# Mixing product on quantised whole numbers, with scales applied at the eviction

**Profile.** One profiled execution on the slowest core, in us unless ns is written; L12 is line 12 of the kernel. 1 busy time (PEld: TensorE's weight loads), 2 busy tenths in 40 slices (PEclk: granted clock), 3 DMA queues, 4 the chain that ended last, 5 costly groups with the idle time before them and its releaser, 6 DMA issues.

```text
span 1577.6 us, 25811 instructions
## 1 busy us (share of the span) xinstructions
PE 1456.4 (92%) x7672; PEld 1239.3 (79%) x7672; DVE 953.8 (60%) x1872; ACT 592.0 (38%) x1293; POOL 827.8 (52%) x998
## 2 busy tenths in 40 slices
PE   6799698889999999999978999999999999999958
PEld 5655587678888888888867888888897989898846
DVE  7775877466656656566563555565556464646644
ACT  3565264243434334334323433333333342433311
POOL 4379254475666566555353564546464554636430
PEclk9899999999999999999999999999999999999979
DMA  4100055187778678677841655554646464655640
GB/s 153 47 1 1 14 207 154 64 265 239 256 221 263 215 249 265 214 242 247 259 145 40 211 190 172 178 181 149 217 140 219 146 219 146 198 161 179 199 149 27
DMA packets 200464, 269.87 MB, mean 171 GB/s; under 512 B 12594, under 2 KB 144050, under 8 KB 199890
## 3 DMA queue, kind: packets, MB, share of 16 engines
q1 hardware_dynamic: 200402, 269.12, 52.9%
HBM read 167.36 MB, written 101.71 MB: 171 GB/s over the span
## 4 chain that ended last, share of the span: by engine, by line
PE 78%; DVE 9%; issue 5%; POOL 3%; DMA 3%; ACT 2%; ACTq 0%; POOLq 0%; SPq 0%; DVEq 0%
PE bank L843 19%; PE bank L727 16%; PE bank L728 16%; PE bank L729 16%; PE bank L1776 3%; PE bank L1803 2%; DVE negm L1026 2%; POOL P L1417 2%; PE bank L817 1%; DMA moved<-PR 1%; PE bank L1730 1%; PE bank L1665 1%; DMA PD<-moved 1%; PE bank L1712 1%; PE bank L1727 1%
## 5 line engine op out<-in xcount | busy, mean ns | idle before, releaser
L1157 POOL TENSOR_SCALAR PR<-PR,lrec 128x768 f32<-128x768 f32 x256 | 233.1, 911 | 463.7 <-DVE lrec L1039 460.1
L843 PE MATMUL bank<-PT,V 128*128 128x256 f32 x1536 | 361.7, 386 | 25.7 <-issue 24.5
L843 PEld LDWEIGHTS bank<-PT,V 128*128 128x128 f32 x1536 | 288.8, 194 | 64.1 <-issue 28.1
L1047 DVE STREAM_TRANSPOSE PT<-PD 128x768 f32<-128x768 f32 x256 | 248.4, 971 | 41.3 <-DMA PD<-moved 39.3
L933 ACT ACTIVATE PR<-bank,nmx,qsc 128x768 f32<-128x768 f32 x128 | 127.0, 993 | 292.2 <-DVE nmx L1031 292.2
L937 ACT ACTIVATE PR<-bank,negm 128x768 f32<-128x768 f32 x128 | 115.5, 902 | 250.1 <-DVE negm L1034 250.1
L727 PE MATMUL bank<-KTh,qTh 128*128 128x512 f32 (+1 forms) x512 | 185.8, 363 | 13.1 <-ACT PR L937 5.0
L728 PE MATMUL bank<-KTl,qTh 128*128 128x512 f32 (+1 forms) x512 | 173.4, 339 | 0.0
L729 PE MATMUL bank<-KTh,qTl 128*128 128x512 f32 (+1 forms) x512 | 173.0, 338 | 0.0
L1034 DVE TENSOR_REDUCE negm<-bank 128x1 f32<-128x768 f32 x128 | 121.3, 948 | 29.9 <-PE bank L729 27.7
L1026 DVE TENSOR_REDUCE negm<-bank 128x1 f32<-128x768 f32 x128 | 121.0, 945 | 18.8 <-PE bank L729 18.6
(11 more groups left out here) (250 smaller groups left out, 3108.4 us busy)
## 6 DMA issues: line engine op xcount, KB each, us to landing
moved<-PR SPq DMA_DIRECT2D x256, 384.0 KB, 2.9
PD<-moved SPq DMA_DIRECT2D x256, 384.0 KB, 3.6
WQraw<-in_wq SPq DMA_DIRECT2D x64, 256.0 KB, 3.9
WOraw<-in_wo SPq DMA_DIRECT2D x64, 256.0 KB, 3.9
WKVraw<-in_wkv SPq DMA_DIRECT2D x16, 512.0 KB, 3.9
GUraw<-in_gu SPq DMA_DIRECT2D x8, 896.0 KB, 5.1
WDraw<-in_wd SPq DMA_DIRECT2D x7, 512.0 KB, 3.3
C2raw<-in_ctx SPq DMA_DIRECT2D x1, 2048.0 KB, 10.5
```

Of the source, the lines that this page charges most:

```text
L843: ins = pe.matmul(m[:, 0:2 * P], V[:, base + k, :], PT[:, i % 2, k, :], start=(k == 0), stop=(k == KT6 - 1))
L1047: v.transpose(dst.rearrange("p k (c j) -> p c k j", c=4), PD[:, t % 4, :].rearrange("p (c k i) -> p c k i", c=4, i=32))\
L1157: pool.tensor_scalar(PR[:, t % 4, :], PR[:, t % 4, :], lrec[:, t % 4:t % 4 + 1], 1.0, ALU.mult, ALU.mult).then_inc(s.pn, 1)
```

**Old kernel.**

| | before |
|---|---|
| median of 3 runs | 1578.85 us (1575.31 to 1581.52) |
| the profiled execution | 1579.37 us, span 1577.6 us |
| granted TensorE clock, mean | 0.968 |
| PE busy | 1456.4 us (92%) |
| DVE busy | 953.8 us (60%) |
| ACT busy | 592.0 us (38%) |
| POOL busy | 827.8 us (52%) |
| chain that ended last | PE 78%, DVE 9%, issue 5%, POOL 3%, DMA 3%, ACT 2% |

**Reference program.**

```python
def fake_quant(x, scale, zp):
    q = jnp.clip(jnp.round(x / s + z), QMIN, QMAX)      # 0 .. 255
    return (q - z) * s
q1 = fake_quant(x1, x1_scale, x1_zp)
q2 = fake_quant(x2, x2_scale, x2_zp)
return jnp.matmul(q1, q2)
...
x = x + _L0_attn_ref(_layernorm(x, axis=-1), ...)
x = x + _L0_xattn_ref(_layernorm(x, axis=-1), ctx_4096, ...)
x = x + _L0_ffn_ref(_layernorm(x, axis=-1), ...)
```

**Modification.** The context and the normed input keep their quantised values less 128. With q' = q - 128 and z' = 128 - z the product is s1 s2 (q1' + z1') (q2' + z2'). z1' is added to the input where it is evicted after turning; z2' becomes a number per token, z2' s1 s2 (sum of q1' + 512 z1'), which ScalarE adds to X; s1 s2 is applied where the product is added to X. The context then needs no low part, and the product is made of two matmuls per 128 rows instead of three. Quantising takes three operations instead of four, and the context's moves from VectorE (operations of 2048 elements in the first eight head steps) to GpSimd (operations of 1024 elements in the first twelve).

```diff
-                act.activation(turned(stage, t, 0), src.rearrange("p (k n) -> p k n", k=KC),
-                               ACT.Copy).then_inc(xt_hi, 1)
+                if stage == LNQ:
+                    act.activation(turned(stage, t, 0), src.rearrange("p (k n) -> p k n", k=KC),
+                                   ACT.Identity, bias=mix[:, 0:1]).then_inc(xt_hi, 1)
...
+                v.scalar_tensor_tensor(out=turned(stage, t, 1),
+                                       in0=PS[t].rearrange("p (k n) -> p k n", k=KC),
+                                       scalar=mix[:, 0:1], in1=turned(stage, t, 0).bitcast(F32),
+                                       op0=ALU.add, op1=ALU.subtract).then_inc(xt_lo, 1)
...
+            def context_quantised(b, i):
+                k = 2 * (i % 2)
+                raw, out = [x[:, b, k:k + 2, :].rearrange("p k n -> p (k n)") for x in (C2raw, C2h)]
+                n = 6 * b + i
+                if n == 0:
+                    pool.wait_ge(ld_ctx, 16)
+                    pool.wait_ge(qz, 1)
+                if i >= 2:
+                    pool.wait_ge(c2_q, n - 1)
+                if i < 2:
+                    pool.tensor_scalar(raw, raw, rquant[:, 2:3], quant[:, 3:4], ALU.mult, ALU.add)\
+                        .then_inc(c2_q, 1)
+                elif i < 4:
+                    pool.tensor_scalar(raw, raw, MAGIC, MAGIC, ALU.add, ALU.max).then_inc(c2_q, 1)
+                else:
+                    pool.tensor_scalar(out, raw, MAGIC + 255.0, -(MAGIC + 128.0), ALU.min, ALU.add)\
+                        .then_inc(c2_q, 1)
...
-                if n >= 8:
-
-                    b, k = (n - 8) // KC, n % KC
-                    pool.wait_ge(c2_q, 8)
-                    pool.tensor_scalar(C2h[:, b, k, :], C2raw[:, b, k, :], 1.0, 1.0, ALU.mult,
-                                       ALU.mult).then_inc(c2_hi, 1)
-                    pool.wait_ge(c2_hi, n - 7)
-                    pool.tensor_tensor(C2l[:, b, k, :], C2raw[:, b, k, :],
-                                       C2h[:, b, k, :].bitcast(F32), ALU.subtract).then_inc(c2_lo, 1)
+                if n < 12:
+                    context_quantised(n // 6, n % 6)
...
+            def offset(t):
+                act.wait_ge(xn_done, 4 * LNQ + t + 1)
+                act.activation(INTER[:, t, 0:D], XN[:, t, :], ACT.Copy, accum_out=xsum[:, t:t + 1])\
+                    .then_inc(x_sum, 1)
+                act.wait_ge(x_sum, 2 * t + 1)
+                act.activation(shift[:, t:t + 1], xsum[:, t:t + 1], ACT.Identity, bias=mix[:, 4:5],
+                               scale=mix[:, 3:4]).then_inc(x_sum, 1)
+                act.wait_ge(x_sum, 2 * t + 2)
+                act.activation(X[:, t, :], X[:, t, :], ACT.Identity, bias=shift[:, t:t + 1])\
+                    .then_inc(x_off, 1)
+
+            act.wait_ge(consts, 10)
+            turn_act(act, LNQ, range(0, 1))
+            offset(0)
+            turn_act(act, LNQ, range(1, 2))
             gu_high(0)
+            offset(1)
             turn_act(act, LNQ, range(2, 3))
+            offset(2)
             gu_high(1)
             turn_act(act, LNQ, range(3, 4))
+            offset(3)
...
-                three(pe, PS[4 + t],
-                      [(XTh[:, k, t * P:(t + 1) * P], XTl[:, k, t * P:(t + 1) * P],
-                        C2h[:, t // 2, k, :], C2l[:, t // 2, k, :]) for k in range(KC)])\
-                    .then_inc(mm_done, 1)
+                for k in range(KC):
+                    for x in (XTh, XTl):
+                        ins = pe.matmul(PS[4 + t], x[:, k, t * P:(t + 1) * P], C2h[:, t // 2, k, :],
+                                        start=(k == 0 and x is XTh), stop=(k == KC - 1 and x is XTl))
+                ins.then_inc(mm_done, 1)
...
             for n in range(17):
...
-                if n < 8:
-                    context_quantised(n)
...
+                if phase:
+                    v.wait_ge(x_off, t + 1)
+                    v.scalar_tensor_tensor(out=X[:, t, :], in0=PS[4 + t], scalar=mix[:, 2:3],
+                                           in1=X[:, t, :], op0=ALU.mult, op1=ALU.add)\
+                        .then_inc(x_upd, 1)
...
                         (rquant[:, 0:1], quant[:, 1:2], ALU.mult, ALU.add),
-                        (MAGIC, -MAGIC, ALU.add, ALU.add),
-                        (0.0, 255.0, ALU.max, ALU.min),
-                        (rquant[:, 1:2], quant[:, 0:1], ALU.add, ALU.mult))):
+                        (MAGIC, MAGIC, ALU.add, ALU.max),
+                        (MAGIC + 255.0, -(MAGIC + 128.0), ALU.min, ALU.add))):
```

More of the change, by code:

```diff
@@ L221, in build @@
         rquant = keep("rquant", [P, 4])
+        mix = keep("mix", [P, 8])
+        xsum = keep("xsum", [P, NT])
+        shift = keep("shift", [P, NT])
         stats = keep("stats", [P, NT, 6])
@@ L264, in build @@
         C2raw = r("C2raw", [P, 2, KC, D])
-        C2l = at("C2l", [P, 2, KC, D], F32R, r.end - size([P, 2, KC, D], F32))
         LATE1 = r.end
@@ L453, in build @@
         c2_q = sem("c2_q")
-        c2_hi = sem("c2_hi")
-        c2_lo = sem("c2_lo")
+        x_sum = sem("x_sum")
+        x_off = sem("x_off")
         qz = sem("qz")
@@ L709, in turn_act @@
                 src = PS[t].bitcast(BF16)[:, 0:D] if stage == LNF else PS[t]
-                act.activation(turned(stage, t, 0), src.rearrange("p (k n) -> p k n", k=KC),
-                               ACT.Copy).then_inc(xt_hi, 1)
+                if stage == LNQ:
+                    act.activation(turned(stage, t, 0), src.rearrange("p (k n) -> p k n", k=KC),
+                                   ACT.Identity, bias=mix[:, 0:1]).then_inc(xt_hi, 1)
+                else:
+                    act.activation(turned(stage, t, 0), src.rearrange("p (k n) -> p k n", k=KC),
+                                   ACT.Copy).then_inc(xt_hi, 1)
         def turn_dve(v, stage, t):
             v.wait_ge(xt_hi, 4 * stage + t + 1)
-            v.tensor_tensor(turned(stage, t, 1), PS[t].rearrange("p (k n) -> p k n", k=KC),
-                            turned(stage, t, 0).bitcast(F32), ALU.subtract).then_inc(xt_lo, 1)
+            if stage == LNQ:
+                v.scalar_tensor_tensor(out=turned(stage, t, 1),
+                                       in0=PS[t].rearrange("p (k n) -> p k n", k=KC),
+                                       scalar=mix[:, 0:1], in1=turned(stage, t, 0).bitcast(F32),
+                                       op0=ALU.add, op1=ALU.subtract).then_inc(xt_lo, 1)
+            else:
+                v.tensor_tensor(turned(stage, t, 1), PS[t].rearrange("p (k n) -> p k n", k=KC),
+                                turned(stage, t, 0).bitcast(F32), ALU.subtract).then_inc(xt_lo, 1)
         def low(stage, t=NT - 1):
@@ L1394, in _ @@
                                ALU.subtract).then_inc(wo0_s, 1)
+            pool.wait_ge(ld_c, 64)
+            pool.tensor_scalar(mix[:, 0:1], quant[:, 1:2], -1.0, 128.0, ALU.mult, ALU.add)\
+                .then_inc(consts, 1)
+            pool.tensor_scalar(mix[:, 1:2], quant[:, 3:4], -1.0, 128.0, ALU.mult, ALU.add)\
+                .then_inc(consts, 1)
+            pool.tensor_tensor(mix[:, 2:3], quant[:, 0:1], quant[:, 2:3], ALU.mult).then_inc(consts, 1)
+            pool.wait_ge(consts, 8)
+            pool.tensor_tensor(mix[:, 3:4], mix[:, 1:2], mix[:, 2:3], ALU.mult).then_inc(consts, 1)
+            pool.wait_ge(consts, 9)
+            pool.tensor_scalar(mix[:, 4:5], mix[:, 3:4], mix[:, 0:1], float(D), ALU.mult, ALU.mult)\
+                .then_inc(consts, 1)
             pool.wait_ge(pj_raw, 2 * NT)
@@ L1571, in inner_scaled @@
                                scale=qrecip2[:, t:t + 1]).then_inc(iq_m, 1)
-            turn_act(act, LNQ, range(0, 2))
+            def offset(t):
[12 more added lines that the diff above has]
+            turn_act(act, LNQ, range(1, 2))
             gu_high(0)
+            offset(1)
             turn_act(act, LNQ, range(2, 3))
+            offset(2)
             gu_high(1)
             turn_act(act, LNQ, range(3, 4))
+            offset(3)
             def token_scaled(t):
@@ L1751, in _ @@
             turn_pe(pe, LNQ, 0)
-            pe.wait_ge(c2_lo, 2 * KC)
+            pe.wait_ge(c2_q, 12)
             for t in range(NT):
@@ L1987, in add_to_stream @@
                 v.wait_ge(mm_done, 4 * phase + t + 1)
-                v.tensor_tensor(X[:, t, :], X[:, t, :], PS[4 + t], ALU.add).then_inc(x_upd, 1)
+                if phase:
[3 more added lines that the diff above has]
+                        .then_inc(x_upd, 1)
+                else:
+                    v.tensor_tensor(X[:, t, :], X[:, t, :], PS[4 + t], ALU.add).then_inc(x_upd, 1)
                 v.wait_ge(x_upd, 4 * phase + t + 1)
@@ L1996, in quantised @@
                         (rquant[:, 0:1], quant[:, 1:2], ALU.mult, ALU.add),
-                        (MAGIC, -MAGIC, ALU.add, ALU.add),
-                        (0.0, 255.0, ALU.max, ALU.min),
```

(7 more changed lines are left out.)

**After the run.** Change in run time: +0.54%.

The changed kernel took 1585.56 us (median of 5 runs, 1582.63 to 1587.67), the one before 1575.31 us beside it (1573.61 to 1581.52): a ratio of 1.0054, 95% interval 1.0033 to 1.0074. It is slower, by about 0.5%. The profiled execution took 1585.56 us.

The account below looks back on a forecast made before the run. GpSimd's scalings were taken to bound head steps 2 to 6, VectorE the mixing stage. Gains of 5.5 + 1 + 2.2, about 8.7 us, and some tenths from waits gave 1569.5 us, 8 in 10 between 1564 and 1576.

Parts of the forecast that it names:

- the new operation: Each head step's added GpSimd operation, 1024 elements: about 1.2 us by a 512-element copy's 0.62 us, fitting the idle 1.64 us.
- the 5.5 us and 1 us: Attention head steps: about 5.5 us gained over seven steps, about 1 us in all in steps 9 to 15.
- the named danger: Attention: scalings stay 4.20 us, new GpSimd operations take 2.56 us each; ends at about 1590 us; slower given 0.05.
- The contention: Head steps 2 to 6: VectorE's 1.38 us context operations cost GpSimd's scalings 0.95 us, 4.20 against 3.25 us.
- The gain per step: Attention: seven head steps shrink by 0.7 to 0.95 us each, less if TensorE limits; about 5.5 us.
- the later steps: Head steps 9 to 15: full GpSimd is relieved of copy and subtraction, TensorE close behind; about 1 us in all.
- The mixing stretch: Mixing stage, chain on VectorE: four quantising operations per token tile become three, about 0.55 us each; 2.2 us over four tiles.

**Why the prediction was wrong.**

**The main cause.** The change moved the context's quantising to GpSimd, and eight of its twelve operations there are pairs of add and max or of min and add, which take GpSimd 3.63 us for 1024 elements, where a multiply and add of the same size takes 1.19 us. GpSimd also scales the attention's rows of P, 3.22 us per head step. In seven head steps 3.22 + 3.63 us follow each other without a pause: these steps come every 6.8 us, where TensorE alone would allow 5.16 us. With only the max and min of these eight operations replaced by a multiplication they took 1.05 us, and the kernel took 1569.43 us, ratio 0.9949 to the kernel before, against 1585.56 us with them, ratio 1.0054. Of the 16 us between these two (18 us if each is compared with the kernel before that ran beside it), 11.1 us stand in the traces between the first scaling of P and the first norm behind the attention (104.31 against 93.17 us). The rest of the change costs no time that shows: with the context's quantising put back on VectorE and all else as changed, the kernel took 1574.77 us, ratio 0.9982.

**The step that failed.** The prediction priced the new operation by its size: a GpSimd copy of 512 elements took 0.62 us, so 1024 would take about 1.2 us and fit into the 1.64 us for which GpSimd waits in each step. That copy is a multiply and multiply. The price held for the four operations with multiply and add (1.19 us) and was a third of the truth for the eight others (3.63 us); these do not fit into the wait, and the rest of them stretches the step. So the 5.5 us and 1 us that the sum took off for the head steps came out as a loss of 5 to 7 us. The page GPSIMD Engine Reference of the Trainium skill says, under Engine selection, that one-input elementwise work on GpSimd runs at roughly line rate. The runs are in keeping with that for the pairs made of multiplication, alone or with an addition (1024 elements in 1.05 us, about one a nanosecond in each partition), and not for the others (3.63 us); the measurement decides. On VectorE the add and max takes 1.37 us for 2048 elements.

**What the named danger got right.** The prediction's way to a slower kernel was a slow GpSimd operation, priced at 2.56 us by a subtraction's rate, together with scalings that stay at 4.20 us. Its first half came true, and dearer, for eight of the twelve operations; its second did not. Its sum of 4.20 + 2.56 us, 6.76 us a step, lies close to the 6.8 us measured, but by luck: the two parts are 3.22 and 3.63 us.

**The contention was read rightly.** Before, VectorE worked on the context in the same steps, and the scalings took 4.20 us instead of 3.22 us. Without VectorE's operations they took 3.22 us in every step; with the operations put back on VectorE they took 4.19 us beside a VectorE operation of 1.37 us and 3.22 us after the last one. So VectorE's 1.37 us cost GpSimd 0.97 us. Rows of the kernel before show where: one scaling of 256 elements that starts 0.28 us behind VectorE's operation takes 1.44 us, a later one 0.48 us.

```profile
85.39 1.38 DVE L1970 TENSOR_SCALAR C2raw<-C2raw,rquant,quant 128x2048 f32<-128x2048 f32 x1
...
85.67 1.44 POOL L1417 TENSOR_SCALAR P<-P,Lrec 128x256 f32<-128x256 f32 x1
...
87.55 0.48 POOL L1417 TENSOR_SCALAR P<-P,Lrec 128x256 f32<-128x256 f32 x1
```

The Trainium skill, in SBUF — State Buffer under Who interferes with whom, says that VectorE in a mode with two ports and GpSimd share a pair of SBUF ports, and that the later one waits for the whole instruction. The trace fits that: the scaling that came second ended 0.34 us behind VectorE's operation, and the loss stands in it alone. Which mode VectorE was in, and the ports, no trace here shows.

**The gain per step was at the low end, and the later steps gave none.** Once GpSimd was relieved (the kernel without max and min), steps came every 5.16 us with the chain on TensorE, 0.7 us less than the 5.85 us before; the forecast was 0.7 to 0.95 us. From step 9 on the period had been 5.14 to 5.19 us already, with GpSimd full and the chain on TensorE; the forecast of about 1 us there was wrong: from the scalings of step 9 to those of step 15 went 31.06 and 30.93 us in the two traces before, and 30.92 us without max and min.

**The mixing stretch did as forecast.** It takes 31.9 to 32.1 us instead of 34.6 to 34.8 us, 2.5 to 2.9 us less where 2.2 us were forecast. One quantising operation of about 0.55 us less per tile explains most of it, as forecast. The forecast left out two terms that partly cancel: the eight evictions on VectorE became 0.06 us longer each (0.74 to 0.75 against 0.68 us), about 0.5 us in all, and VectorE's two subtractions for the next weights took 2.6 us instead of 3.5 us.

**What stays open.** The medians differ by 8 to 10 us. Two traces of each kernel place 2.5 to 4.3 us of that in the two touched stretches (136.0 to 136.2 us against 131.9 to 133.5 us). The rest lies ahead of them and behind them, in stages to which the change adds only five small GpSimd operations on constants, and whose duration also varies by 5 us between executions of one kernel; whether a part of it follows from the change could not be told. The same holds for the 5 to 7 us between the changed kernel and the one without max and min that the attention's stretch does not hold. Why GpSimd needs more time for some pairs stays open too.

**What to carry to other kernels.**

Price an operation on GpSimd by a row of the same pair of operations, not by a row of the same size: between two pairs there was a factor of 3.5 here. Before moving work to an engine with idle time, compare the work's duration with the idle time of one step of the loop, since what does not fit in is paid in every step. A gain and a loss of a few microseconds in neighbouring stretches show only when the trace is cut at the same events in both kernels.

**What the runs showed of the hardware that was not expected.**

GpSimd's operations with two numbers fall into two classes at 1024 elements of 32-bit floats: add and multiply, multiply and add, multiply and multiply with numbers in the instruction 1.05 us (multiply and add with scalars read from a tile 1.19 us); multiply and max, min and multiply, add and max, min and add, max and min, add and add all 3.62 to 3.66 us. Among these the class goes by the pair, not by the count of dear operations: add is fast beside a multiplication and slow beside another add; writing the reduced-precision type made no difference (1.05 and 3.64 us against 1.05 and 3.63 us).
